# Two-layer gated cross-attention and experts: in the second layer, ranks and places of the tokens computed behind the first chunk of the shared branch

### What is the reference?

```python
def _L1_ffn_ref(hidden_states, W_gate_router, expert_bias, Wg, Wu, Wd, Wg_s, Wu_s, Wd_s):
    TOP_K = 2
    ...
    logits = x @ W_gate_router                     # 2048 tokens x 8 experts
    scores = jax.nn.sigmoid(logits.astype(jnp.float32))
    _, sel = jax.lax.top_k(scores + expert_bias, TOP_K)
    top_scores = jnp.take_along_axis(scores, sel, axis=1)
    top_scores = top_scores / (top_scores.sum(-1, keepdims=True) + EPS)
    shared = jax.nn.silu(x @ Wg_s) * (x @ Wu_s) @ Wd_s      # F = 192
    ...
    out_all = jnp.einsum('enf,efd->end', h, Wd)
    routed = out_all[exp, jnp.arange(exp.shape[0])]
    out = shared.at[tok].add(routed * w[:, None])
    return out
...
x = x + jnp.tanh(g_ffn[1]) * _L1_ffn_ref(_layernorm(x), ...)
```

### Which lines change?

In the second layer `rank()` moves on TensorE from ahead of the four chunks to behind the gate and up products of chunk 0, and `place_tokens()` moves on VectorE from ahead of the chunks to behind the two gate-up products of chunk 0, as both stand in the first layer. `weigh()` stays ahead of the chunks. No instruction is added or removed.

```diff
@@ -1401,8 +1401,6 @@
                 logits(n - 2)
             logits(QT // 2 - 2)
             logits(QT // 2 - 1).then_inc(logits_ready, 1)
-            if l == 1:
-                rank()
             pe.wait_ge(copied, QT // 2)
             for c in range(NC):
                 pe.wait_ge(x_split, c + 1)
@@ -1420,7 +1418,7 @@
                                              x[:, c % 2, b].bitcast(F32R), start=(p == 0),
                                              stop=(p == len(products) - 1))
                         last.then_inc(gate_up[which], 1)
-                if c == 0 and l == 0:
+                if c == 0:
                     rank()
                 for t in range(CH // P):
                     n = c * (CH // P) + t
@@ -1595,7 +1593,6 @@
                 then(dve.tensor_copy(slot_expert[:, :], expert[:, :]))
 
             if l == 1:
-                place_tokens()
                 weigh()
             for c in range(NC):
                 for f in range(FT):
```

### What did one profiled run look like?

How to read it: one execution, slowest core, us unless ns; L and a number is a source line. 1 busy time by engine, 2 the same in 40 slices (tenths; PEclk the granted TensorE clock), 3 DMA queues, 4 the chain that set the end, 5 groups by cost and what they waited for, 6 DMA issues and landing times. The chain is left out here.

```text
span 1746.2 us, 23802 instructions
## 1 busy us (share of the span) xinstructions
PE 1489.2 (85%) x7833; PEld 873.6 (50%) x7834; DVE 1150.9 (66%) x2271; ACT 862.1 (49%) x1547; POOL 239.4 (14%) x381
## 2 busy tenths in 40 slices
PE   5668888779997999993599999999999999686883
PEld 3333333278885888883253333433343334654552
DVE  4738989564212676775499999999999972631334
ACT  3214767622213555551217777777777777221110
POOL 2000000001200344330000000000000000064641
PEclk9787999978998999996659999999999999688996
DMA  8934112030104889972623212111121100524115
GB/s 285 351 143 135 54 43 56 17 122 15 37 1 156 317 333 340 343 282 81 179 78 75 47 25 48 25 24 24 33 39 25 24 2 1 123 83 156 42 40 167
DMA packets 108142, 190.84 MB, mean 109 GB/s; under 512 B 10798, under 2 KB 80419, under 8 KB 108039
## 3 DMA queue, kind: packets, MB, share of 16 engines
q1 hardware_dynamic: 98129, 159.31, 28.8%
q0 software_dynamic: 7584, 27.93, 4.3%
q10 hardware_dynamic: 2326, 2.31, 0.5%
HBM read 145.20 MB, written 43.79 MB: 108 GB/s over the span
## 5 line engine op out<-in xcount | busy, mean ns | idle before, releaser
L1099 DVE TENSOR_REDUCE attend_piece_max<-attend_p_bank 128x1 f32<-128x400 f32 (+3 forms) x1280 | 669.6, 590 | 65.9 <-PE attend_p_bank L982 53.2
L1079 ACT ACTIVATE attend_probs<-attend_s_bank 128x512 f32<-128x512 f32 (+1 forms) x1053 | 549.5, 605 | 232.1 <-PE attend_s_bank L996 231.7
L982 PE MATMUL attend_p_bank<-attend_k_st,attend_q_st 62*128 62x400 f32 (+2 forms) x1280 | 416.8, 436 | 40.3 <-DMA attend_q_st<-q_rows 18.1
L996 PE MATMUL attend_s_bank<-attend_q_st,attend_k_st 64*128 64x512 f32 (+1 forms) x1053 | 390.9, 448 | 38.7 <-ACT attend_probs L1079 13.4
L996 PEld LDWEIGHTS attend_s_bank<-attend_q_st,attend_k_st 64*128 64x128 f32 (+1 forms) x1053 | 168.5, 184 | 347.2 <-ACT attend_probs L1079 326.6
L1013 PE MATMUL attend_o_bank<-attend_probs,attend_v_st 128*32 128x512 f32 (+1 forms) x2176 | 291.6, 608 | 2.4 <-ACT attend_probs L1079 2.3
L982 PEld LDWEIGHTS attend_p_bank<-attend_k_st,attend_q_st 62*128 62x128 f32 x1280 | 208.8, 195 | 88.3 <-issue 37.8
L1839 DVE TENSOR_TENSOR slots_w_low<-slots_w_up,slots_w_high 128x2048 fp32r<-128x2048 f32 x44 | 100.6, 2287 | 41.7 <-ACT slots_w_high L1835 41.7
L1609 DVE TENSOR_TENSOR share_hid<-share_b_bank,share_g_act 128x512 f32<-128x512 f32 (+1 forms) x40 | 27.5, 690 | 125.5 <-PE share_b_bank L1419 104.9
L957 POOL COPY attend_v_st<-attend_values 128x64 f32<-128x64 f32 (+1 forms) x32 | 9.2, 296 | 692.3 <-PE attend_o_bank L1013 660.3
L1835 ACT ACTIVATE slots_w_high<-slots_w_up 128x2048 fp32r<-128x2048 f32 x44 | 84.0, 1909 | 3.2 <-DMA slots_w_up<-in_L_ffn_W_dram 3.0
(11 more groups left out here) (269 smaller groups left out, 1877.0 us busy)
## 6 DMA issues: line engine op xcount, KB each, us to landing
slots_w_up<-in_L_ffn_W_dram SPq DMA_DIRECT2D x44, 1024.0 KB, 8.3
slots_w_dn<-in_L_ffn_W_dram SPq DMA_DIRECT2D x23, 1024.0 KB, 5.6
prep_raw<-in_mask_BxSxS_ik_dram POOLq DMA_DIRECT2D x16, 800.5 KB, 8.5
attend_q_st<-q_rows SPq DMA_DIRECT2D x64, 128.0 KB, 3.0
sorted<-keep_zeros SPq DMA_DIRECT2D x6, 1088.0 KB, 7.9
k_rows<-prep_k_part SPq DMA_DIRECT2D x8, 800.5 KB, 6.6
attend_k_st<-k_rows SPq DMA_DIRECT2D x32, 200.1 KB, 3.5
collect_back<-back SPq DMA_DIRECT2D x9, 512.0 KB, 7.4
```

Of the source, the lines that this page charges most:

```text
L982: last = pe.matmul(bank[:, 0:even(kn)], q_st[rows, slot, t * P:(t + 1) * P].bitcast(F32R), k_st[rows, slot, k0:k0 + even(kn)].bitcast(F32R ...
L996: last = pe.matmul(out, k_st[rows, hs, kt * P:kt * P + kn].bitcast(F32R), q_st[rows, hs, q0:q0 + CH].bitcast(F32R), start=True, stop=not m ...
L1079: act.activation(probs[0:kn, (kt + hs) % RING, q0:q0 + CH], score_bank(i, h, hs, kt, c)[0:kn, :], ACT.Exp).then_inc(exp_done, 1)
L1099: dve.tensor_reduce(dst, bank_of(i, n)[:, 0:kn], AX.X, ALU.max).then_inc(entry_done, 1)
```

### What were the times without the change?

| what | us |
|---|---|
| time, median of 3 runs | 1747.66 (1739.51 to 1748.48) |
| profiled execution, its own time | 1747.97 |
| its span | 1746.2 |
| this stage in the second layer, first to last instruction before the wait for the scatters | 1496.91 to 1577.89 |
| last instruction of the shared branch in it (ScalarE) ends | 1577.36 |
| TensorE busy in the whole span | 1489.2 (85%) |
| VectorE busy in the whole span | 1150.9 (66%) |
| GpSimd busy in the whole span | 239.4 (14%) |

### What was predicted before the run?

The prediction took the kernel to be bound by the scatter, which waits for the places, not by TensorE. With 0 gained and 7.7 us lost, 1747.7 + 7.7 = 1755.4 us, range 1750 to 1761.

### Faster or slower?

The kernel needs nearly the same time, 0.49% more.

| | us |
|---|---|
| before, median of 33 runs | 1745.83 (1736.22 to 1755.03) |
| after, median of 33 runs | 1754.23 (1747.76 to 1762.97) |
| ratio | 1.0049, interval 1.0037 to 1.0062 |
| difference by the medians | +8.4 (the interval is 6.5 to 10.8) |
| profiled execution after, its own time and span | 1750.41, 1748.6 |

The change costs about half a per cent. The two profiled executions differ by 2.4 us only (1750.41 less 1747.97), so one can't be laid on the other from the span's start. The stage is read from a mark of its own instead: the start of the operation that writes the chosen experts, up to which both kernels do the same. It stands at 1523.63 us before and at 1518.51 us after.

What follows compares the result with a forecast made beforehand.

Steps and rivals of the forecast that it cites:

- the scatter sets the stage's end: End of the second layer's stage: bound by 32 GpSimd scatters, 1534.45 to 1576.93 us; next load at 1582.53 us once landed.
- the gain of the new order lies off the path: Chunk 0's down products start about 5 us earlier and the shared branch ends earlier, beside a later scatter: 0 gained.
- The places' delay: VectorE's chain for the places starts at 1534.0 to 1535.2 us, 7.0 to 8.2 us late, still taking 6.6 us.
- Ranking and VectorE's second product: Behind chunk 0's products, ending at 1532.8 us: ranking adds about 1 us, VectorE's product ends meanwhile, chain starts near 1534.0.
- up to 1.2 us more: Chunk 0's products on TensorE: losing the early start at 1523.97 us may delay the clock's rise, costing this much.
- the upper part of the forecast: Start of the places' chain: up to 1535.2 us, 8.2 us late, if TensorE's clock rises later in chunk 0.
- its loss of 7.7 us: Whole kernel: 0 gained and 7.7 us lost by the later places, added to 1747.7 us; 0.44%.
- Slower by over 0.5%: Outcome class for the whole kernel's time, given a chance of 0.40.
- the same: Outcome class of no change in the whole kernel's time, chance 0.57; the forecast 0.44% lay just inside it.
- The way that was feared: TensorE stays at its slow clock through all chunk 0 products: places 10 us late, time 1757.7 us; no separate chance given.

### Why was the prediction right?

The main cause of the loss: the second layer's stage ends with a scatter of 32 indirect transfers that GpSimd issues one after another over 43 us and that can't start before the tokens' places are known. The change put the places behind the first chunk's gate and up products, so the scatter started 6.8 us later, and the next stage's first load came 6.9 us later (65.82 us against 58.90 us behind the choice of the experts). By the times the kernel became 8.4 us slower (ratio 1.0049, 1.0037 to 1.0062). The Trainium skill, "DMA: Bandwidth & Descriptors", section "SWDGE vs HWDGE vs iDMA", says that for transfers issued from GpSimd a core of it runs software that computes the descriptors. The traces agree with a pace set by the issuing engine: one scatter each 1.26 us (0.96 busy and 0.30 between), while the shared branch ran beside it and after it had ended. There is one exception. One or two scatters of each full series took 1.6 to 2.3 us, and each of these lies across one of VectorE's two subtractions of 128x1024 elements (1.21 us), which prepare later chunks. In the changed kernel the scatters of 2.05 us at 1538.90 and of 2.27 us at 1548.81 stand beside the subtractions at 1538.90 and 1549.04. Before and after have two such scatters each, so they are no part of the difference; that the subtractions cause them was not tested.

- **That the scatter sets the stage's end, not TensorE or the shared branch, was right.** It was read from two rows: the last scatter's issue ended 0.5 us behind the shared branch, and the load, which waits for the landing, 4.6 us after that. With half of the scatters left out in both orders the same change turned into a gain: 1733.78 us with the new order against 1741.04 us with the old, with the load 8.96 us sooner, right behind the shared branch's end.
- **That the gain of the new order lies off the path was right.** The first chunk's down products start 5.75 us sooner (5 were forecast). They also took 3.75 us and not 6.66, which the prediction had not counted: before, TensorE had idled 6.97 us ahead of them and was granted 0.50 of its clock in their first 4.25 us; after, it had idled 0.41 us and was granted 1.00. The shared branch ends 8.7 us sooner. All of it went into waiting for the scatter: from the shared branch's end to the load there were 5.2 us before and 20.8 us after.
- **The places' delay was put slightly too large.** They were forecast 7.0 to 8.2 us late, with 7.7 in the sum; the two traces show 6.83. Ranking and VectorE's second product were given 1.2 us behind the chunk's last gate and up product; the chain of the places started 0.72 us behind it. The ranks themselves took 0.60 us at the full clock (1527.88 to 1528.48 us), inside VectorE's product, so they added nothing of their own. The products, without the ranks ahead of them, were given up to 1.2 us more; they took 7.52 us instead of 7.15 in these traces. In two other runs with the ranks behind them the clock rose later and they took 8.4 and 8.5 us; the places then started 11.1 and 10.9 us behind the choice of the experts instead of 10.2, which is 7.7 and 7.5 us late. So the upper part of the forecast was not empty.
- **The time was right, in part by luck.** 1755.4 us was forecast, 1754.23 was measured. The forecast started from a median of 3 runs, 1747.7 us, where 33 runs give 1745.83, and its loss of 7.7 us was 0.7 under the measured 8.4; the two errors partly cancel. The loss itself lies within the measured 6.5 to 10.8 us. "Slower by over 0.5%" had been given 0.40 and "the same" 0.57; with a ratio of 1.0049 the result lies on that edge. The way that was feared, a slow clock through all gate and up products of the chunk, was in none of the eight traces.
- **Which half of the change costs: either.** With the places alone moved and the ranks left ahead, the kernel took 1754.62 us (1.0045) and the load came 6.25 us late. With the ranks alone moved, the load came 6.9 and 7.3 us late in two traces, and the ratios were 1.0020 and 1.0040. The chain of the places needs both its turn on VectorE and the ranks from TensorE, and either comes only behind the chunk's products, so the losses don't add.
- **What stays open** is 1.5 us between the load's delay of 6.9 us and the 8.4 us of the medians, which is inside the interval. One candidate was a clock that returns later in the next stage because TensorE idles 24 us ahead of it instead of 8. The second block of rows there was computed at the half clock behind idle times of 3.5, 7.5, 10.1 and 24.0 us and at the full clock behind 8.3 and 24.0 us. From the load to its last matmul TensorE took 134.25 us before and 133.19 us after. With TensorE kept busy in the gap the kernel still took 7.05 us more than before (1.0037, 1.0016 to 1.0058). So the traces show no such cost; the times alone could not exclude a small one.

### What carries over to other kernels?

Where a stage ends with a long series of transfers paced by one engine, what releases its first transfer is the critical work, however small; put the compute that fills the engines behind it. Look at what ends last, and by how much: here the two ends lay 0.5 us apart in issue and 4.5 us apart in effect (with half of the scatters left out the load came at 54.4 us instead of 58.9), and halving the scatter alone turned a loss into a gain of 7 us. And compare two traces from a point up to which both do the same, not from the span's start.

### What did the runs show of the hardware that was not expected?

From the stage's start to the choice of the experts, where both kernels do the same, one profiled execution took 26.7 us (1496.93 to 1523.63) and the other 23.6 us (1494.92 to 1518.51), by TensorE's clock amid the transposes and router products. Stretches of the kernel before (length, then busy time and count of TensorE's matmuls, its weight loads, VectorE, ScalarE and GpSimd, then granted clock, DMA share and GB/s):

```profile
1502.40:1505.60 3.20, 3.20 (x18) 3.20 (x17) 1.77 (x6) 1.03 (x2) 0.00 (x0) 0.50 1.05 278
1506.00:1515.60 9.60, 9.60 (x48) 9.60 (x49) 0.00 (x0) 2.87 (x5) 0.00 (x0) 0.50 1.12 260
```

and of the changed one, the same work:

```profile
1500.40:1503.60 3.20, 3.20 (x32) 3.20 (x31) 1.76 (x6) 1.62 (x3) 0.00 (x0) 0.99 1.05 280
1504.00:1513.60 9.60, 9.60 (x49) 9.60 (x47) 0.00 (x0) 3.08 (x4) 0.00 (x0) 0.50 1.13 246
```

In 3.20 us TensorE did 32 matmuls at the full clock (0.99) and 18 at the half one (0.50). It fell back to half, 1.2 GHz, in the changed kernel while it had been busy in all of the 3.20 us before, and in the kernel before it stayed at half from 1500 to 1520 us, in which it was busy for 19.4 us. The Trainium skill, "TensorE: Matmul & The Clock Gate", Part 1, says that "the default state is throttled, and activity releases the throttle". The products of chunk 0 agree: their pairs went from 1.14 to 0.62 us within the chunk both before and after the change. The stretch of transposes and narrow router products (8 columns each) does not, and what makes the clock fall amid them no run here shows. It is no effect of the change: over the eight traces, from the stage's start to the choice of the experts, the old order took 20.5 us in one and 26.7 us in another, and the new order 23.6 us in one and 26.7 us in another, with the same code in it. In the old order's 20.5 us the granted clock was 0.99 for 7 us of this work (1506 to 1513 us), and TensorE did 66 matmuls in them. These up to 6.2 us add to the spread of the times.
